# Graph network in one kernel: selection ahead of the sums, shorter lags, a longer degree ring

## The chip, the cores and the metric

The kernel runs on one core of a Trainium2 chip. The time is the device time of one execution in microseconds (us), from launch to end, as the median of several runs. Five engines with an instruction queue each work on it: TensorE (PE, matmuls), VectorE (DVE), ScalarE (ACT), GpSimd (POOL, here nearly only the issuer of indirect gathers) and SyncE (SP, transfers). They wait for each other by semaphores only.

## The reference

The graph has 100,000 nodes with 16 features and 50,000 edges, sorted by target (`dst`). Two residual parts follow each other:

```
h = relu(layernorm(x))
x = x + gcn4(h)        # norm = dinv[src]*w*dinv[dst]; deg counts a self loop of weight 2
                       # four layers 16-128-128-128-16: segment_sum(norm * (h@w)[src], dst) + b, relu between
h = relu(layernorm(x))
W_rel = w_comp @ V                                  # one 16x16 matrix for each of 90 edge types
e   = concat([h[src]@Ws.T, he@Ws.T, h[dst]@Ws.T]) @ Wa.T     # one number per edge
msg = einsum('ei,eio->eo', h[src], W_rel[type]) * e
x = x + segment_sum(msg, dst)
```

A segment sum is done on TensorE: for a tile of up to 128 edges, a one-hot matrix (which node of the block an edge goes to) times the gathered and weighted rows.

## The kernel before, in words

Nodes are cut in 160 blocks of 625 (125 partitions of 5 nodes). Layer 0, 1 and 2 go block by block: three tiles of edges each, so 480 gathers per layer. Layer 3 and the relation stage go by 40 groups of four blocks, with 11 tiles a group. There is no planner: each engine has a `step(t)` written by hand, and `run_steps` unrolls the first steps, loops over rounds of four with `Fori`, and unrolls the drain. `t.back(k)` is the block that entered k steps ago, so k is the lag of a piece of work; `slot` is the block's place in a round of four. `hold` is a wait with a nop behind it, so nothing later on that engine passes it. The stages in order:

1. **Setup.** VectorE centres x in ten chunks (`centred(k)`, L470 to L472), finds for each block where its edges start (`begin_i`), fills the slots, and at the end builds five column masks (L546) and weights (L549).
2. **Degree.** 40 batches of four blocks. VectorE's `onehot` (L693) waits until the matmuls of batch n - RING are done, TensorE's `step` (L752) waits until ScalarE has copied that batch's bank, ScalarE's `empty` (L667) copies. `finish(h)` (from L709) closes each of three sections; VectorE runs RING batches of the next section ahead of it. GpSimd has one memset (L642) here.
3. **Guards.** `general_path` is a branch that is not taken for this input. Ahead of each, SyncE clears the semaphores that the stage before has retired (L862), alone: 27, 25, 15 and 16 of them, while the other engines meet it at the next barrier.
4. **Layer 0** (`first_layer`). GpSimd first gathers three lists (L1150: targets, sources, weights of the group slots), then 480 tiles of rows (L1001). TensorE's step: sums of block t (L1242), turn of t-2 (L1270), hidden product of t-3 (L1278), next product of t-4 (L1289). ScalarE and VectorE copy that last result at t-5.
5. **Layers 1 and 2** (`wide_layer`): untouched by the change.
6. **Layer 3.** VectorE's `weighted(r)` waits for all 11 gathers of its group on one semaphore, then multiplies tiles 0 to 5 and 6 to 10 in two instructions (L1678); TensorE's first two blocks need only the first of these.
7. **Relation stage.** A step takes 3 tiles (2 in slot 3). For one step b:
   - TensorE turns the edge types into a row for each tile (L2063, tile `rl_p_t`);
   - ScalarE makes a one-hot of the type in two instructions, `Abs` (L1948) and `Relu` (L1951), tile `rl_typeT`;
   - TensorE *selects* each edge's matrix (L2072, tile `rl_p_w`, two buffers);
   - VectorE multiplies and reduces (`products`, L1970 to L1977), `messages` (L1983), `place` (L1991, tile `rl_msgx`);
   - ScalarE makes the one-hot of targets (`onehot`, L1931 and L1936, tile `rl_oh`);
   - TensorE *sums* (L2049, tile `rl_acc`, one bank for each pair of blocks);
   - after slots 1 and 3 VectorE ends a pair with `add_sums`, `join_sums` and `finish` (L2005, L2012, L2018), which frees the bank for the next round.

   In TensorE's step t stand the sums of t-3, the type turn of t, and the selection of t-1, in this order. The selection waits for `Relu` of t-1 and for `place` of t-3 (which frees its buffer); the sums wait for `place` of t-3 too. ScalarE's step t is: indices of t+3, scalars of t+1, `Abs` and `Relu` of t, one-hot of t-1.

Of the kernel before, what the change touches and what calls it, by code (L numbers as in the profile page):

```python
# [24 lines left out]
I32 = mybir.dt.int32  # L25
BF16 = mybir.dt.bfloat16
# [4 lines left out]
P = 128  # L31
N = 100000
E = 50000
C = 16
# [129 lines left out]
def build(nc, x, src, dst, edge_attr, edge_type, edge_weight, w0, b0, w1, b1, w2, b2, w3, b3,  # L164
          Ws, Wa, weight, w_comp, out):
    top = ExitStack()
    with top:
# [76 lines left out]
        TINY = float(np.finfo(np.float32).tiny)  # L244
        with ExitStack() as both_phases:
# [12 lines left out]
            with ExitStack() as ph:  # L258
# [22 lines left out]
                mask = t("mask", [P, COLS, G, NB], BF16)  # L281
# [49 lines left out]
                s_mask = sem("su_column_masks_ready")  # L331
                TAILS = 4 * 2 + 1
                dst_rows = dst.rearrange("(t p) -> t p", p=EP)
                with nc.Block() as block:
# [110 lines left out]
                    def _(dve):  # L445
# [21 lines left out]
                        def centred(k):  # L467
# [114 lines left out]
            RING = 2  # L582
            SECTIONS = ((0, 20), (20, 30), (30, BATCHES))
            with ExitStack() as ph:
# [54 lines left out]
                with nc.Block() as block:  # L639
                    @block.gpsimd  # L640
                    def _(pool):
                        pool.memset(scal[:, :, DI:DI + 2 * COLS], 0.0).then_inc(s_clear, 1)  # L642

# [11 lines left out]
                    def _(act):  # L655
# [9 lines left out]
                        def empty(b):  # L665
                            hold(act, s_mm, b.n + 1)
                            act.copy(deg_parts[:, bass.ds(b.n * GB, GB), :].rearrange("p b k -> p (b k)"),  # L667
                                     acc[0:BP, b.par, 0:GB * 3 * COLS]).then_inc(s_fin, 1)
# [11 lines left out]
                    def _(dve):  # L680
# [9 lines left out]
                        def onehot(b):  # L690
                            if b.from_(RING):
                                dve.wait_ge(s_mm, b.n - (RING - 1))
                            dve.tensor_tensor(  # L693
                                oh[:, b.par, :, :], nodes_h[:, :].rearrange("p (a n) -> p a n", a=1)
# [48 lines left out]
                    def _(pe):  # L743
                        pe.wait_ge(s_cut, 12)

                        def step(b):
# [3 lines left out]
                            for u in range(GB):  # L750
                                for g in range(G):
                                    mm = pe.matmul(acc[0:BP, b.par, u * 3 * COLS:(u + 1) * 3 * COLS],  # L752
                                                   oh[:, b.par, u * G + g, :],
# [53 lines left out]
        def general_path(name, width, target, before, after, tab=None, dots=False, flag=covered_i):  # L807
# [7 lines left out]
            with ExitStack() as ph:  # L815
# [42 lines left out]
                with nc.Block() as block:  # L858
                    @block.sync
                    def _(sp):  # L860
                        for finished in over:
                            sp.sem_clear(finished)  # L862
# [46 lines left out]
                    def _(pe):  # L909
                        with pe.If(uncovered(pe, flag)):  # L910
# [18 lines left out]
                    def _(dve):  # L929
# [1167 lines left out]
```

## Time and profile before

| | us |
|---|---|
| median of 3 runs | 3278.55 (3276.94 to 3280.29) |
| the profiled execution's own time | 3275.6 |
| its span | 3273.8 |
| setup, degree, guards: until layer 0's first work | 227.4 |
| layer 0, until layer 1's first work | 629.9 |
| layer 1 | 625.0 |
| layer 2 | 616.1 |
| layer 3 | 580.6 |
| relation stage | 594.8 |

Busy over the span: TensorE 80%, GpSimd 68%, VectorE 61%, ScalarE 43%. In the page's 40 slices TensorE's granted clock is 0.9 to full nearly everywhere, but 0.5 through layer 3. A time in a timeline row is when the instruction starts, then its length; in square brackets is how long its engine sat idle ahead of it, and what ended that. Rows of equal instructions that follow each other are merged; the end of merged TensorE rows is modelled. The span leaves 1.8 us of the execution's own time outside.

### The profile page before, as it was taken

Reading aid. Unit: us, or ns where it says so; the run is one execution under the profiler, and the core shown is the slowest. Engines: PE = TensorE matmul, PEld = TensorE weight load, DVE = VectorE, ACT = ScalarE, POOL = GpSimd, SP = SyncE. Lnnn points to the kernel's source line nnn. Section 1 sums busy time; section 2 is a strip of 40 time slices with the busy share of each in tenths; the row PEclk is TensorE's granted clock in tenths of the full one; section 3 lists DMA queues with packets and bytes.
Section 4 is the critical chain, followed back from the end, with each engine's and each line's share of the span. In section 5 each row is a group of like instructions: output and inputs, shape, how many; then the busy total and the mean of one; then the engine's idle time right before and its main releaser. Section 6 shows DMA issues by size and latency. Waiting matters only on the chain. (4 is left out here: it accounts for less than half of the span.)

```text
span 3273.8 us, 74997 instructions
## 1 busy us (share of the span) xinstructions
PE 2616.6 (80%) x17637; PEld 2409.5 (74%) x17637; DVE 1985.3 (61%) x4543; ACT 1423.2 (43%) x4289; POOL 2222.9 (68%) x2347
## 2 busy tenths in 40 slices
PE   1438888888799999997999999666665558888888
PEld 0438888888699999997999998665555546666666
DVE  8956555555576566654444444455555547777777
ACT  2104444444222222222222222355555538888887
POOL 1017777777577777766777777677777747777775
PEclk9999999999899999998999999755555559999999
DMA  6123333333587777875555555211111111111111
GB/s 110 26 62 79 93 93 89 93 93 93 161 235 220 222 226 224 223 207 144 148 148 151 149 150 145 74 20 19 19 19 19 19 18 17 18 18 17 18 19 17
DMA packets 281699, 320.67 MB, mean 98 GB/s; under 512 B 161994, under 2 KB 184365, under 8 KB 281581
## 3 DMA queue, kind: packets, MB, share of 16 engines
q1 hardware_dynamic: 180951, 191.04, 21.3%
q0 software_dynamic: 75120, 76.93, 12.9%
q10 hardware_dynamic: 25574, 52.09, 4.2%
q8 instruction: 20, 0.33, 0.0%
q14 instruction: 34, 0.28, 0.0%
HBM read 190.71 MB, written 129.92 MB: 98 GB/s over the span
## 5 line engine op out<-in xcount | busy, mean ns | idle before, releaser
L1001 POOL DMA_INDIRECT l_rows<-t,l_idx x960 | 914.0, 952 | 335.1 <-issue 268.2
L1472 DVE TENSOR_SCALAR l_oh<-l_nodes_by_column,l_scalars 127x365 f32<-127x365 f32 (+2 forms) x960 | 506.9, 583 | 546.4 <-PE l_p_sum L1524 539.3
L1524 PE MATMUL l_p_sum<-l_oh,l_rows 128*128 128x219 f32 (+5 forms) x3840 | 683.4, 327 | 46.6 <-DMA l_rows<-t,l_idx 29.4
L1524 PEld LDWEIGHTS l_p_sum<-l_oh,l_rows 128*128 128x128 f32 x3840 | 617.4, 192 | 104.4 <-issue 67.5
L1562 ACT ACTIVATE l_hiddenT<-l_p_sum 128x375 f32<-128x375 f32 (+1 forms) x640 | 241.5, 429 | 806.4 <-PE l_p_sum L1524 796.4
L1001 POOL DMA_INDIRECT l_rows<-y_narrow,l_idx x480 | 457.9, 954 | 146.3 <-issue 131.7
L1885 POOL DMA_INDIRECT rl_rows<-h_and_dot,rl_idx x440 | 415.2, 944 | 161.3 <-issue 110.1
L1754 PE MATMUL l_acc<-l_rowx,l_oh 128*125 128x80 f32 x1520 | 329.5, 417 | 239.8 <-DVE l_rowx L1678 213.3
L1634 POOL DMA_INDIRECT l_rows<-y_narrow,l_idx x440 | 417.2, 948 | 148.5 <-issue 133.8
L1754 PEld LDWEIGHTS l_acc<-l_rowx,l_oh 128*125 128x125 f32 x1520 | 322.2, 331 | 247.0 <-issue 247.0
L1534 PE MATMUL l_p_z<-W,l_hiddenT 128*125 128x128 f32 (+1 forms) x3200 | 393.7, 264 | 0.2
L1534 PEld LDWEIGHTS l_p_z<-W,l_hiddenT 128*125 128x125 f32 x3200 | 375.4, 189 | 0.4 <-issue 0.4
L2049 PE MATMUL rl_acc<-rl_msgx,rl_oh 128*125 128x160 f32 x1520 | 251.2, 314 | 71.5 <-DVE X L2018 52.0
L2049 PEld LDWEIGHTS rl_acc<-rl_msgx,rl_oh 128*125 128x125 f32 x1520 | 224.3, 195 | 109.3 <-issue 106.7
L1517 PE MATMUL l_p_sum<-ident,l_own 125*128 125x125 f32 x1600 | 230.8, 275 | 23.3 <-DMA l_own<-t 23.3
L2072 PE MATMUL rl_p_w<-Wr,rl_typeT 90*128 90x256 f32 x880 | 238.2, 405 | 1.2 <-ACT rl_typeT L1951 1.2
L1242 PE MATMUL l_acc<-l_rowx,l_oh 128*125 128x80 f32 x960 | 138.0, 281 | 114.8 <-DVE l_s L1209 81.0
L1242 PEld LDWEIGHTS l_acc<-l_rowx,l_oh 128*125 128x125 f32 x960 | 120.5, 193 | 135.4 <-issue 134.8
L1970 DVE TENSOR_TENSOR rl_prod<-rl_p_w,rl_rows 128x768 f32<-128x768 f32 (+1 forms) x160 | 142.0, 887 | 126.5 <-PE rl_p_w L2072 126.5
L1278 PE MATMUL l_p_hidden<-l_sumT,W0x 85*128 85x125 f32 x1600 | 212.4, 281 | 0.0
L1517 PEld LDWEIGHTS l_p_sum<-ident,l_own 125*128 125x128 f32 x1600 | 189.5, 150 | 23.6 <-issue 23.6
L1289 PE MATMUL l_p_z<-W,l_hiddenT 128*125 128x128 f32 x1600 | 204.7, 275 | 2.2 <-DVE l_post L1231 2.2
(225 smaller groups left out, 3701.4 us busy)
## 6 DMA issues: line engine op xcount, KB each, us to landing
l_own<-t SPq DMA_DIRECT2D x320, 280.0 KB
t<-l_post SPq DMA_DIRECT2D x160, 280.0 KB
t<-l_post ACTq DMA_DIRECT2D x160, 280.0 KB
l_rows<-t,l_idx POOLq DMA_INDIRECT x960
l_rows<-y_narrow,l_idx POOLq DMA_INDIRECT x920, 2.3
l_own<-t SPq DMA_DIRECT2D x320, 32.5 KB
rl_rows<-h_and_dot,rl_idx POOLq DMA_INDIRECT x440, 2.3
h_and_dot<-l_h SPq DMA_DIRECT2D x40, 166.0 KB
```

What stands on the lines that cost most here:

```text
L1001: pool.indirect_dma_start(out=rows[:, b.slot, g, :], out_offset=None, in_=tab, in_offset=bass.IndirectOffsetOnAxis(ap=idx[:, b.slot, g:g + ...
L1242: mm = pe.matmul(acc[0:BP, t.par, 0:BC], oh[:, t.slot, g, :], rowx[:, t.par, g, :], start=g == 0, stop=g == G - 1)
L1472: ins = dve.tensor_scalar(hot(b.par, g, 0, LIVE), nodes_cp[0:LIVE, :, lo // COLS:hi // COLS], sc[0:LIVE, b.slot, D0 + g:D0 + g + 1], sc[0: ...
L1517: pe.matmul(p_sum[:, b.par, k, at_c:at_c + BP], own[:, b.slot, c * H:(c + 1) * H], ident[0:BP, 0:BP], is_transpose=True, start=at_c == 0, ...
L1524: mm = pe.matmul(sum_bank(b.par, k, lo // COLS, hi // COLS), rows[:, b.slot, g, :], hot(b.par, g)[:, first:last, :], start=False, stop=g = ...
L1534: mm = pe.matmul(p_z[0:BP, b.par, c * F:(c + 1) * F], hidT[:, b.par, c, :], Wt[:, :], start=True, stop=True)
L1562: ins = act.activation(hidT[:, t.par, first:last, :], sum_bank(t.par, k), ACT.Relu, scale=2.0)
L1634: pool.indirect_dma_start(out=rows[:, r.slot, k, :], out_offset=None, in_=yn_tab, in_offset=bass.IndirectOffsetOnAxis(ap=idx[:, r.slot, k: ...
L1754: mm = pe.matmul(acc[0:BP, r.par, u * BC:(u + 1) * BC], oh[:, r.par, at:at + BP], rowx[:, r.par, k, :], start=k == held[0], stop=k == held ...
L1885: pool.indirect_dma_start(out=rows[:, b.slot, g, :], out_offset=None, in_=h_tab, in_offset=bass.IndirectOffsetOnAxis(ap=idx[:, b.slot, g:g ...
L2049: mm = pe.matmul(acc[0:BP, u // 2, u % 2 * 2 * BC:(u % 2 + 1) * 2 * BC], oh[:, b.slot, at:at + BP], msgx[:, b.par, k - lo, :, :].rearrange ...
L2072: mm = pe.matmul(p_w[:, b.par, g * C * C:(g + 1) * C * C], typT[:, b.par, g * P:(g + 1) * P], Wr[:, :], start=True, stop=True)
```

## The change

- **Setup:** the mean is no longer scaled by an instruction of its own; its factor moves into a fused subtraction. Mask and weight of a column become one instruction.
- **Degree:** RING 4 in place of 2 (one-hots and banks by `slot` in place of `par`). The gathers of the target and source lists move from the head of layer 0 to GpSimd's queue in this stage, into tiles that are allocated earlier.
- **Guards:** the clears are dealt out to SyncE, VectorE and TensorE.
- **Layer 0:** turn, hidden product, next product and the final copies each one step earlier (t-1, t-2, t-3, t-4), and in TensorE's and ScalarE's step the turn and its copy stand behind the hidden product and its activation.
- **Layer 3:** two semaphores for each ring slot, one for tiles 0 to 5 and one for tiles 6 to 10.
- **Relation stage:** in TensorE's step selection, turn, sums; VectorE ends a pair at `t.back(4)`.

The diff, cut to its core:

```diff
-                            c(dve.tensor_scalar(mean[:, :], mean[:, :], 1.0 / C, None, ALU.mult))
-                            dve.tensor_tensor(Y3[:, n, :], X3[:, n, :], spread(mean[:, :], BP, CH * COLS, C),
-                                              ALU.subtract).then_inc(s_cen, 1)
+                            dve.scalar_tensor_tensor(out=Y3[:, n, :], in0=spread(mean[:, :], BP, CH * COLS, C),
+                                                     scalar=-1.0 / C, in1=X3[:, n, :], op0=ALU.mult, op1=ALU.add
+                                                     ).then_inc(s_cen, 1)
...
                         for j in range(COLS):
-                            dve.tensor_scalar(mask[:, j, :, :], dc[:, :, :], float(j), None, ALU.is_equal
-                                              ).then_inc(s_mask, 1)
-                            dve.wait_ge(s_mask, j + 1)
-                            c(dve.tensor_tensor(scal[:, :, WC + j:WC + G * COLS:COLS].rearrange("p b g -> p g b"),
-                                                mask[:, j, :, :], w[:, :, :], ALU.mult))
+                            c(dve.scalar_tensor_tensor(out=scal[:, :, WC + j:WC + G * COLS:COLS].rearrange("p b g -> p g b"),
+                                                       in0=dc[:, :, :], scalar=float(j), in1=w[:, :, :],
+                                                       op0=ALU.is_equal, op1=ALU.mult))
...
-            RING = 2
+            RING = 4
...
                         pool.memset(scal[:, :, DI:DI + 2 * COLS], 0.0).then_inc(s_clear, 1)
+                        for tile, tab in ((lanes_room[0], dst_tab), (lanes_room[1], src_tab)):
+                            pool.indirect_dma_start(
...
-                        for finished in over:
+                        for finished in over[0::3]:
                             sp.sem_clear(finished)
...
-                            b = t.back(5)
+                            b = t.back(4)
...
-                        dve.wait_ge(s_g[r.slot], (r.round + 1) * 16 * GT)
-                        for lo, hi in ((0, FIRST_TILES), (FIRST_TILES, GT)):
+                        for piece, (lo, hi) in enumerate(PIECES):
                             n = hi - lo
+                            dve.wait_ge(s_g[r.slot][piece], (r.round + 1) * 16 * n)
...
-                        b, o = t.back(2), t.back(3)
+                        b, o = t.back(2), t.back(4)
```

TensorE's queue in the relation stage, the body of the loop before (L2049 sums, L2063 type turn, L2072 selection; one row stands for the two to six matmuls of a step):

```order
L2049 MATMUL rl_acc<-rl_msgx,rl_oh 125x160 x6
L133 REGISTER_ALU
L2063 ISA
L2063 MATMUL rl_p_t<-rl_types_half,rl_pick 90x384
L2072 MATMUL rl_p_w<-Wr,rl_typeT 128x256 x2
L2049 MATMUL rl_acc<-rl_msgx,rl_oh 125x160 x6
L2063 MATMUL rl_p_t<-rl_types_half,rl_pick 90x384
L133 REGISTER_ALU
L2072 MATMUL rl_p_w<-Wr,rl_typeT 128x256 x3
L2049 MATMUL rl_acc<-rl_msgx,rl_oh 125x160 x2
```

and the body of the same loop in the changed kernel (L2058 sums, L2080 type turn, L2072 selection):

```order
L2072 MATMUL rl_p_w<-Wr,rl_typeT 128x256 x2
L133 REGISTER_ALU
L2080 ISA
L2080 MATMUL rl_p_t<-rl_types_half,rl_pick 90x384
L133 ISA
L2058 MATMUL rl_acc<-rl_msgx,rl_oh 125x160 x6
L133 REGISTER_ALU
L2072 MATMUL rl_p_w<-Wr,rl_typeT 128x256 x3
L2080 MATMUL rl_p_t<-rl_types_half,rl_pick 90x384
L2058 MATMUL rl_acc<-rl_msgx,rl_oh 125x160 x6
```

Of each step the selection moved from behind the sums to the front, so that it no longer stands behind them; the type turn of the next step now stands behind the selection, and with it behind the `Relu` that the selection waits for.

GpSimd's queue at the head of layer 0, before:

```order
L1150 DMA l_lanes_dst<-dst_tailed,begin_i 40x1408
L1150 DMA l_lanes_src<-src_tailed,begin_i 40x1408
L1150 DMA l_post<-weight_tailed,begin_i 40x1408
L1001 DMA l_rows<-y_narrow,l_idx 128x16 x24
L1001 DMA l_rows<-y_narrow,l_idx 128x16 x3
```

and after (the two that left stand behind the memset of the degree stage now):

```order
L1156 DMA l_post<-weight_tailed,begin_i 40x1408
L1012 DMA l_rows<-y_narrow,l_idx 128x16 x24
L1012 DMA l_rows<-y_narrow,l_idx 128x16 x3
```

Two gathers fewer stand ahead of the first rows of layer 0.

## Rows read from the trace of the kernel before

**Rows 1.** Windows of layer 0 and of the relation stage: start:end, length, busy by engine.
```profile
core 0: us, PE busy (x) PEld busy (x) DVE busy (x) ACT busy (x) POOL busy (x), PEclk, DMA share, GB/s
...
227.00:857.00 630.00, 525.38 (x4395) 502.23 (x4395) 360.94 (x1308) 277.52 (x1047) 460.62 (x483) 0.99 0.32 90
...
2679.00:3273.80 594.80, 510.98 (x2560) 400.72 (x2560) 457.32 (x1040) 496.12 (x1242) 416.13 (x441) 0.96 0.13 18
```
**Rows 2.** Page, costliest groups, layer 0's gathers: count, busy us, mean ns, idle before.
```profile
L1001 POOL DMA_INDIRECT l_rows<-y_narrow,l_idx x480 | 457.9, 954 | 146.3 <-issue 131.7
```
**Rows 3.** Groups of VectorE's instructions in the setup, 0 to 88 us.
```profile
L549 DVE TENSOR_TENSOR scal<-su_mask,su_slots_w 128x480 f32<-128x480 bf16 x5 | 5.3, 1059 | 0.2
L546 DVE TENSOR_SCALAR su_mask<-su_dc 128x480 bf16<-128x480 f32 x5 | 2.0, 410 | 0.2
L471 DVE TENSOR_SCALAR su_mean<-su_mean 125x80 f32<-125x80 f32 x10 | 2.0, 205 | 0.3
```
**Rows 4.** Degree stage: the one-hots' group, then the timeline of its last section.
```profile
L693 DVE TENSOR_TENSOR dg_oh<-dg_nodes,dg_rows_of_slots 128x1500 bf16<-128x1500 bf16 x40 | 68.4, 1719 | 11.4 <-PE dg_acc L752 10.8 <-DVE half_root L728 0.3
...
188.89 3.35 DVE L693 TENSOR_TENSOR dg_oh<-dg_nodes,dg_rows_of_slots 128x1500 bf16<-128x1500 bf16 x2 [0.34 <-DVE half_root L728]
...
205.21 1.69 PE L752 MATMUL dg_acc<-dg_cut,dg_oh 128*125 x12 [0.22 <-issue]
...
207.32 0.37 DVE L709 TENSOR_TENSOR dg_left<-dg_parts 125x200 f32<-125x200 f32 x1 [2.47 <-ACT dg_parts L667]
```
**Rows 5.** Timeline, end of layer 0: last copy, and first work of layer 1.
```profile
850.88 0.56 DVE L1231 COPY l_post<-l_p_z 125x384 f32<-125x384 f32 x1 [1.77 <-PE l_p_z L1289]
...
857.30 0.38 ACT L1012 COPY l_idx<-src_slot 128x3 int32<-128x3 int32 x3 [5.94 <-PEq L858]
```
**Rows 6.** Line L752: instructions of TensorE's sequencer, ns min/median/max.
```profile
L752 PEldq FUSED_REGOPS  x432: 46/46/60, 110.5 to 206.5; - x144
```
**Rows 7.** Timeline, end of layer 3: VectorE takes up the last group's sums.
```profile
2662.99 0.49 DVE L1689 SCALAR_TENSOR_TENSOR l_own_and_sum<-Y,l_acc 125x320 f32<-125x320 f32 x1 [0.63 <-PE l_acc L1754]
```
**Rows 8.** Relation stage, chain of waits: start us, us, what.
```profile
2702.10 1.87 PE rl_acc L2049 x12
...
2889.86 1.87 PE rl_acc L2049 x12
2903.94 1.87 PE rl_acc L2049 x12
...
3249.86 1.87 PE rl_acc L2049 x12
```
**Rows 9.** Timeline of one group in the relation stage, TensorE and ScalarE.
```profile
2902.64 0.58 ACT L1948 ACTIVATE rl_typeT<-rl_p_t,part 90x384 f32<-90x384 f32 x1
...
2905.74 0.36 PE L2063 MATMUL rl_p_t<-rl_types_half,rl_pick 40*90 40x384 bf16 x1
2906.02 1.56 PE L2072 MATMUL rl_p_w<-Wr,rl_typeT 90*128 90x256 f32 x6
2906.24 0.58 ACT L1948 ACTIVATE rl_typeT<-rl_p_t,part 90x384 f32<-90x384 f32 x1 [0.95 <-PE rl_p_t L2063]
2906.91 0.61 ACT L1951 ACTIVATE rl_typeT<-rl_typeT,ones 90x384 f32<-90x384 f32 x1
2907.42 0.71 PE L2049 MATMUL rl_acc<-rl_msgx,rl_oh 128*125 128x160 f32 x4
2909.61 0.57 ACT L1948 ACTIVATE rl_typeT<-rl_p_t,part 90x384 f32<-90x384 f32 x1
2911.24 1.59 PE L2049 MATMUL rl_acc<-rl_msgx,rl_oh 128*125 128x160 f32 x10 [1.33 <-DVE X L2018]
```
**Rows 10.** Window inside one fall of the clock.
```profile
2882.00:2885.00 3.00, 3.00 (x11) 2.43 (x10) 2.01 (x5) 1.73 (x5) 2.39 (x3) 0.50 0.30 60
```
**Rows 11.** Timeline of the relation stage's start, at the lower clock.
```profile
2686.39 0.61 ACT L1951 ACTIVATE rl_typeT<-rl_typeT,ones 90x384 f32<-90x384 f32 x1
...
2687.15 2.90 PE L2072 MATMUL rl_p_w<-Wr,rl_typeT 90*128 90x256 f32 x6 [1.21 <-ACT rl_typeT L1951]
```

More of the change, by code:

```diff
@@ L909, in _ @@
                     def _(pe):
+                        for finished in over[2::3]:
+                            pe.sem_clear(finished)
                         with pe.If(uncovered(pe, flag)):
@@ L929, in _ @@
                     def _(dve):
+                        for finished in over[1::3]:
+                            dve.sem_clear(finished)
                         with dve.If(uncovered(dve, flag)):
@@ L1245, in step @@
                             b = t.back(2)
+                            if b.has():
+                                hold(pe, s_tc, b.n + 1)
+                                if b.from_(1):
+                                    hold(pe, s_act, b.n)
+                                for c in range(COLS):
+                                    mm = pe.matmul(p_hid[:, c * P:c * P + BP], W0x[:, c * H:(c + 1) * H],
+                                                   sumT[:, b.par, :], start=True, stop=True)
+                                mm.then_inc(s_hid, 1)
+                            b = t.back(1)
                             if b.has():
@@ L1291, in step @@
                                 mm.then_inc(s_z, 1)
-                        run_steps(pe, step, drain=4, head=4 * UNROLL)
+                        run_steps(pe, step, drain=3, head=4 * UNROLL)
                     @block.scalar
@@ L1322, in step @@
                             b = t.back(2)
+                            if b.has():
+                                hold(act, s_hid, b.n + 1)
+                                if b.from_(2):
+                                    hold(act, s_z, b.n - 1)
+                                act.activation(hidT[:, b.par, :, :], chunks(p_hid), ACT.Relu).then_inc(s_act, 1)
+                            b = t.back(1)
                             if b.has():
@@ L1346, in _ @@
                         stage(Step(0, 0))
-                        run_steps(act, step, ahead=1, drain=5, head=4 * UNROLL)
+                        run_steps(act, step, ahead=1, drain=4, head=4 * UNROLL)
                     @block.sync
@@ L1363, in build @@
         first_layer("l0")
+        listed.close()
         def wide_layer(name, tab, Wt, y_out):
@@ L2034, in step @@
                             finish(o)
-                    run_steps(dve, step, drain=3)
+                    run_steps(dve, step, drain=4)
                 @block.tensor
@@ L2074, in step @@
                             mm.then_inc(s_w, 1)
+                        if t.has():
+                            n = tiles_of(t)[2]
+                            if t.from_(2):
+                                hold(pe, s_tc, t.n - 1)
+                            lo, hi, n = tiles_of(t)
+                            pe.matmul(p_t[0:R, t.par, 0:n * P], pick[:, bass.ds(t.round, 1)].broadcast_to([GROUPS, R]),
+                                      types_h[:, lo * P:hi * P], start=True, stop=True).then_inc(s_tt, 1)
+                        if t.back(3).has():
+                            sums(t.back(3))
                     pe.wait_ge(s_gf, 2)
```

64 lines of the change are left out of this document (22 added, 42 removed).

## The prediction

> **What bounds the kernel now.** The windows by stage come first [rows 1]. In layer 0 GpSimd issues 483 gathers and is busy for 460.6 of 630 us, and yet it sets the pace: its group shows 954 ns for one gather and 131.7 us of "issue" idle for 480 of them [rows 2], so a gather takes 0.95 + 0.27 = 1.22 us of its queue, and 480 take 589 us. The other 14.6 us of its idle are waits for others, and what is left of the 630 is head and drain. So inside layers 0 and 3 a shorter lag gives nothing; only their ends can. In the degree stage VectorE alternates with TensorE: 68.4 us of one-hots and 10.8 us of waits for TensorE's matmuls [rows 4].
>
> The relation stage is no gather-bound stage, though nearly: 11 gathers at layer 0's 1.22 to 1.25 us would be 13.4 to 13.7 us a group (416.13 us busy for 441 of them [rows 1]), and the chain of waits repeats after 2903.94 - 2889.86 = 14.08 us [rows 8]. From 2702.10 to 3249.86 are 38 groups, 547.76 us, 14.41 each: 38 times 14.08 would be 535.0, so 12.7 us come from something rarer. The clock tells what: 0.96 over the stage [rows 1], and 0.50 inside one stretch of 3 us [rows 10]. Eight such falls lie between the two rows, so one costs 12.7/8 = 1.59 us; a ninth lies behind them. The fall shown begins under the sums x10, which TensorE starts, once a group, after its longest idle time, 1.33 us [rows 9].
>
> What sets the 14.08? ScalarE's `Abs` starts at 2902.64, 2906.24 and 2909.61, steps of 3.60 and 3.37 us; the other two steps are then 14.08 - 6.97 = 7.11. Only the first holds a wait, 0.95 us for the type turn [rows 9]. That turn stands in TensorE's queue behind 12 sums (they start at 2903.94, the turn at 2905.74), which wait for `place`. ScalarE's own work is 14.08 - 0.95 = 13.13 a group.
>
> **The change, part by part.** All times are in the profiled execution's own time, 3275.6 us (span 3273.8, 1.8 outside), 2.95 below the median of 3278.55.
>
> *Setup.* The ten scalings of the mean are 205 ns each [rows 3]. Some chunks wait for their load or for ScalarE and can't hand the gain on; I take seven of ten, 1.4 us. The five masks are 2.0 us. The fused instruction is not in the trace: if it costs what the weight costs now (1059 ns), the masks vanish whole; if as little as a mask (410), another 3.3 us go; if twice the weight's, 3.3 us are lost. I take the first, as it writes the same tile: 2.0. Together 3.4, bounds -2 to 7.
>
> *Degree.* With four banks VectorE is held no more by the matmuls of two batches ago. Before the last section, whose first one-hots start at 188.89, 32 of 40 have gone; I give that part 0.8 of 10.8 = 8.6 us of waits. Against it two more one-hots run ahead, 2 x 1.72 = 3.4. So the row moves to 188.89 - 8.6 + 3.4 = 183.7. Six one-hots are left instead of eight. The first is there after 1.72 + 0.2; TensorE then needs 1.69 + 0.22 = 1.91 us a batch [rows 4], more than VectorE's 1.72, so 6 x 1.91 = 11.5 us; the copy behind the last is 207.32 - 206.90 = 0.42. Sum 197.5 instead of 207.32. I take 9.5. If TensorE's 1.91 is the pace from the start, about 30 x 0.19 = 5.7 of the waits stay: 4. Not more than 10.8. The two gathers that come here lie beside all of this, on an engine with one memset; if that cover were gone, they would cost the 2.5 us that they save in layer 0.
>
> *Layer 0.* Two gathers less ahead of its first rows: 2 x 1.22, about 2.5 us, all on the path, since GpSimd paces the stage. The drain is one step shorter: the last copy and the wait ahead of it, 0.56 + 1.77 = 2.3 [rows 5]. Together 4.8; bounds 2.5 (the drain's matmuls only close up) to 6. The new order of turn and product moves nothing while GpSimd sets the pace.
>
> *Clears.* Before, 27, 25, 15 and 16 in a row; the longest share is now 9, 9, 5 and 6, so 54 fewer. No row shows one. The nearest is a register instruction of TensorE's sequencer, 46 ns [rows 6], which gives 2.5. From above: the engines waited 5.94 us at the boundary with 25 clears [rows 5]; if nothing but clears filled it, one is 0.24 and the gain 13. From below: nothing, if the barrier itself is the time. I take 3, near the row.
>
> *Layer 3.* GpSimd paces it. Only at its end can VectorE multiply the last group's first six tiles while the last five are gathered. The wait for the sums there is 0.63 us [rows 7]; it and as much again for the multiplication make 1.2, bounds 0 to 2.
>
> *Relation stage.* The selection leads now. It waits for `Relu`, and the next turn stands behind it, so a loop closes: `Abs` start to `Relu` end 2907.52 - 2906.24 = 1.28; 0.15 until the selection starts [rows 11]; three tiles of selection 2907.42 - 2906.02 = 1.40; turn start to `Abs` start 0.50 [rows 9]. That is 3.33 us a step. Where the 12 sums stand between a turn and its selection the step is 0.28 (the turn) + 1.80 + 1.40 = 3.48. ScalarE's own steps are 2.65, 3.37 and 7.11 for two. The larger in each: 3.33 + 3.48 + 7.11 = 13.92, over GpSimd's 13.7. So 0.16 x 38 = 6.1 us from the loop. In the waits: TensorE idles while `Abs` and `Relu` run, 0.50 + 1.28 + 0.15 = 1.93 from turn to selection, less what stands between, the turn 0.28 and the sums, at least 0.71. Its longest idle time is 0.94 us where it was 1.33. I take it that the clock then stays up, and nine falls of 1.59 go: 14.3. The ending of a pair one step later gives VectorE room and holds a bank longer; its next use is two steps off, so it costs nothing; if it does, it is one wait of 0.31 us a pair, some 25 us, which I hold for unlikely.
>
> Against it stands the start. Layer 3 leaves the clock at 0.50, and there six selections take 2.90 [rows 11] instead of 1.56, and now in the loop: 1.28 + 0.15 + 2.83 + 0.70 = 4.96 us a step instead of 3.6. I take three such steps, 4 us; bounds 2 and 8. Net 6.1 + 14.3 - 4 = 16.4, bounds -2 and 24.
>
> The sum: 3.4 + 9.5 + 4.8 + 3 + 1.2 + 16.4 = 38.3. 3275.6 - 38.3 = 3237.3, and on the median's footing 3240.
>
> **The rivals.**
>
> *The falls stay* as frequent as now: TensorE still idles nearly a microsecond, now in every step and not once a group, and 1.33 us were enough in only nine of 40 groups, so idle time alone doesn't decide. Then 14.3 of the gain go: 3254. The Trainium skill, "TensorE: Matmul & The Clock Gate", section "A second HAM failure mode: psum-queue depth-cycling", says that frequent short idles between groups of matmuls make the clock go back and forth. By it the falls are as many or more; by the row of the longest idle they vanish. The traced falls speak for both, so the case keeps its chance of 0.2.
>
> *It doesn't do what it says.* The loop's ends are longer than their rows (each hand-over above is one row), the relation stage stays at 14.41 a group, and the degree stage gives 4: 38.3 - 16.4 - 5.5 = 16.4, so 3262. For it: the new loop is only 1% below the old period.
>
> *Slower: the clock falls in every group.* The place is the wait for `Relu` that each step now has on TensorE. 39 falls of 1.59 are 62 us on a base of 3240 without any: 3302. It decides against the kernel from 38.3/1.59 = 24 falls on, in 40 groups. Against it: the same engine stood longer before in one piece, and three of four groups went without.
>
> **How the numbers follow.** The forecast 0.6, falls stay 0.2, not doing what it says 0.11, a fall in every group 0.04, and 0.05 for what I don't see, near no change. About 0.2%, 6.6 us, is what a measurement of this kernel can tell from no change. Faster: 0.6 + 0.2 + 0.11 and a little of the rest, 0.92; same 0.04; slower 0.04. The range: below, the degree, clears and start of the relation stage at their good ends, 14 us: 3226. Above, the second rival, 3263.
>
> **What would show it.** The relation stage: period 13.9 in the chain; a clock of 0.99; the selection's wait on `Relu`, under 1 us, in place of the wait for `X` ahead of the sums x10. Degree: no wait of the one-hots on TensorE, and the last section's L709 instruction (moved by a few lines) some 13 us earlier, setup's 3.4 among them. Layer 0: first rows 2.5 us sooner after its start. Boundaries: shorter by 1 us with 25 clears. It is wrong if falls are still there by the handful, if the chain repeats after 14.1 or more, or if ScalarE waits as long for the turn as now.

## The result, and the profile after

The changed kernel took 3255.81 us (median of 4 runs, 3250.16 to 3262.34); the kernel before took 3277.74 beside it (3276.76 to 3280.29). The ratio is 0.9932, with a 95% interval of 0.9914 to 0.995. So it is 22 us faster, where 38 were forecast and 3240 was the predicted time. In a second set of runs, below, the same kernel took 3250.59 (0.9905; 0.989 to 0.992). Both times lie in the stated range, but nearer to the price of the first rival (3254) than to 3240, so the time alone doesn't say which mechanism held; the stages do. The runs of this set lie up to 12 us apart, those of before 4 (in a later set, with 13 runs, 11): that spread turned out to be part of the answer.

The profiled execution was the slowest of the four, 3262.3 us with a span of 3260.5. Split where ScalarE starts each stage's first work (the last column is the second trace of the same kernel, from experiment 3; its execution took 3253.06 us):

| stage | before | after | measured | forecast | second trace |
|---|---|---|---|---|---|
| setup | 88.7 | 85.5 | -3.2 | -3.4 | -4.7 |
| degree and its boundary | 138.6 | 130.7 | -7.9 | -9.5 | -7.8 |
| layer 0 | 629.9 | 638.8 | **+8.9** | -4.8 | -4.6 |
| layer 1 | 625.0 | 626.1 | +1.1 | 0 | -1.3 |
| layer 2 | 616.1 | 616.7 | +0.6 | 0 | **+11.8** |
| layer 3 | 580.6 | 580.5 | -0.1 | -1.2 | -2.6 |
| relation stage | 594.8 | 582.2 | -12.6 | -16.4 | -13.4 |
| all clears (within the rows above) | | | about 0 | -3 | |

**The relation stage.** Its window, below layer 0's (columns: TensorE, weight loads, VectorE, ScalarE, GpSimd busy, then the clock):

```profile
216.20:855.00 638.80, 544.48 (x4395) 521.68 (x4395) 361.20 (x1308) 260.29 (x1048) 459.31 (x481) 0.98 0.31 88
2678.30:3260.50 582.20, 510.53 (x2560) 386.23 (x2560) 468.96 (x1040) 497.76 (x1242) 417.13 (x441) 0.98 0.13 18
```

What is left below 1.00 is the start, which still has layer 3's level, and the end. Of the nine falls in between [rows 8, 10] none is there. But the chain of waits repeats more slowly than forecast:

```profile
2776.39 1.55 PE rl_p_w L2072 x6
...
3198.22 1.55 PE rl_p_w L2072 x6
```

Thirty groups lie between these two rows: 421.83 / 30 = 14.06 us a group, against 14.08 before and 13.92 in the forecast. One group on TensorE and ScalarE shows why; these rows answer to [rows 9]:

```profile
2887.35 0.58 ACT L1957 ACTIVATE rl_typeT<-rl_p_t,part 90x384 f32<-90x384 f32 x1
2888.02 0.62 ACT L1960 ACTIVATE rl_typeT<-rl_typeT,ones 90x384 f32<-90x384 f32 x1
...
2890.86 0.58 ACT L1957 ACTIVATE rl_typeT<-rl_p_t,part 90x384 f32<-90x384 f32 x1 [0.85 <-PE rl_p_t L2080]
...
2894.37 0.58 ACT L1957 ACTIVATE rl_typeT<-rl_p_t,part 90x384 f32<-90x384 f32 x1
```
```profile
2888.89 1.53 PE L2072 MATMUL rl_p_w<-Wr,rl_typeT 90*128 90x256 f32 x6 [0.36 <-ACT rl_typeT L1960]
2890.35 0.36 PE L2080 MATMUL rl_p_t<-rl_types_half,rl_pick 40*90 40x384 bf16 x1
2890.64 1.90 PE L2058 MATMUL rl_acc<-rl_msgx,rl_oh 128*125 128x160 f32 x12
2892.39 1.53 PE L2072 MATMUL rl_p_w<-Wr,rl_typeT 90*128 90x256 f32 x6
2893.86 0.36 PE L2080 MATMUL rl_p_t<-rl_types_half,rl_pick 40*90 40x384 bf16 x1
2894.14 0.81 PE L2058 MATMUL rl_acc<-rl_msgx,rl_oh 128*125 128x160 f32 x4
2895.90 1.53 PE L2072 MATMUL rl_p_w<-Wr,rl_typeT 90*128 90x256 f32 x6 [0.95 <-ACT rl_typeT L1960]
```

The loop is the forecast one, `Abs`, `Relu`, selection, turn, `Abs`. Its step is 2890.86 - 2887.35 = 3.51 us and not 3.33: the selection starts 0.25 after the end of `Relu` (2888.64) and not 0.15, and it lasts 1.46 until the turn, not 1.40. From the start of `Abs` to the end of `Relu` it takes 1.29 (1.28 forecast), from the turn to `Abs` 0.51 (0.50). The next step, with 12 sums in it, is 3.51 too (3.48 forecast), and in both traces of this kernel every group but the first takes 13.95 to 14.09 us. TensorE's longest idle time is 0.95 us; 0.94 was forecast.

**Layer 0** loses in one place. GpSimd's queue waits for indices from 250 to 275 us; these are its rows with such a wait, of one to a block:

```profile
250.14 0.95 POOL L1012 DMA_INDIRECT l_rows<-y_narrow,l_idx  x1 [1.07 <-ACT l_idx L1023]
256.91 0.95 POOL L1012 DMA_INDIRECT l_rows<-y_narrow,l_idx  x1 [3.25 <-ACT l_idx L1023]
263.59 0.95 POOL L1012 DMA_INDIRECT l_rows<-y_narrow,l_idx  x1 [3.20 <-ACT l_idx L1023]
270.10 0.94 POOL L1012 DMA_INDIRECT l_rows<-y_narrow,l_idx  x1 [3.06 <-ACT l_idx L1023]
```

Over the whole stage its waits for `l_idx` are 17.9 us, 13.3 more than before (4.6). The cause stands on TensorE, here the six matmuls of a block's sums:

```profile
263.76 1.39 PE L1248 MATMUL l_acc<-l_rowx,l_oh 128*125 128x80 f32 x6
...
270.41 1.39 PE L1248 MATMUL l_acc<-l_rowx,l_oh 128*125 128x80 f32 x6
...
276.15 1.25 PE L1248 MATMUL l_acc<-l_rowx,l_oh 128*125 128x80 f32 x6
...
279.69 0.78 PE L1248 MATMUL l_acc<-l_rowx,l_oh 128*125 128x80 f32 x6
```

Until 276 us a matmul takes nearly twice what it takes later, and a block of layer 0 then fills TensorE for 6.7 us, while GpSimd needs 3 x 1.25 = 3.75. The clock column reads 1.00 all this time, but it has nothing to read there: the first entry of the trace's record of the clock is a rise to 1.00 at 277.1 us, just where the slow matmuls end. The kernel before has the same slow matmuls at its head, but they end some 16 us earlier, and its first entry, again a rise, stands at 260.4:

```profile
254.72 1.39 PE L1242 MATMUL l_acc<-l_rowx,l_oh 128*125 128x80 f32 x6
...
260.85 0.78 PE L1242 MATMUL l_acc<-l_rowx,l_oh 128*125 128x80 f32 x6
```

The slow blocks are five there and ten here. In the other traces, too, the first rise falls together with the last slow block, and experiment 7 has a slow stretch that the record covers, at 0.50. So the head runs at the lower level of the clock, 1.2 GHz where 2.4 is full. Whether the new lags made ten of five, or chance, the first two experiments were to tell.

**Degree.** The one-hots' waits for TensorE fell from 10.8 to 2.8 us [rows 4]:

```profile
L700 DVE TENSOR_TENSOR dg_oh<-dg_nodes,dg_rows_of_slots 128x1500 bf16<-128x1500 bf16 x40 | 66.4, 1712 | 3.6 <-PE dg_acc L759 2.8 <-DVE half_root L735 0.3
```
```profile
181.89 9.88 DVE L700 TENSOR_TENSOR dg_oh<-dg_nodes,dg_rows_of_slots 128x1500 bf16<-128x1500 bf16 x6
...
196.37 0.37 DVE L716 TENSOR_TENSOR dg_left<-dg_parts 125x200 f32<-125x200 f32 x1 [4.61 <-ACT dg_parts L674]
```

The row that stood at 207.32 stands at 196.37; 3.2 us of that is setup's, 7.75 the stage's. In the setup, the instruction that makes mask and weight at once takes what the weight alone took (1059 ns [rows 3]):

```profile
L550 DVE SCALAR_TENSOR_TENSOR scal<-su_dc,su_slots_w 128x480 f32<-128x480 f32 x5 | 5.3, 1066 | 0.2
```

### The profile page after: what moved, and what is told of

The parts are those of the page before. It is cut to its first block and busy times, and to the rows that moved or that the text cites. A ratio compares the mean times of both kernels' runs of the same rounds, so it can differ in the third digit from the quotient of the medians.

```text
span 3260.5 us, 75003 instructions
## 1 busy us (share of the span) xinstructions
PE 2645.9 (81%) x17637; PEld 2417.9 (74%) x17637; DVE 1993.0 (61%) x4528; ACT 1408.2 (43%) x4289; POOL 2228.1 (68%) x2347
## 3 DMA queue, kind: packets, MB, share of 16 engines
q0 software_dynamic: 75120, 76.93, 12.6%
## 5 line engine op out<-in xcount | busy, mean ns | idle before, releaser
L1762 PE MATMUL l_acc<-l_rowx,l_oh 128*125 128x80 f32 x1520 | 339.1, 419 | 227.7 <-DVE l_rowx L1686 201.2
L1762 PEld LDWEIGHTS l_acc<-l_rowx,l_oh 128*125 128x125 f32 x1520 | 324.9, 329 | 241.7 <-issue 241.7
L2072 PE MATMUL rl_p_w<-Wr,rl_typeT 90*128 90x256 f32 x880 | 233.3, 399 | 60.6 <-ACT rl_typeT L1960 51.1
L1333 ACT ACTIVATE l_hiddenT<-l_p_hidden 128x625 f32<-128x625 f32 x160 | 111.0, 694 | 336.9 <-PE l_p_hidden L1257 336.9
L2058 PE MATMUL rl_acc<-rl_msgx,rl_oh 128*125 128x160 f32 x1520 | 249.6, 311 | 0.0
L2072 PEld LDWEIGHTS rl_p_w<-Wr,rl_typeT 90*128 90x128 f32 x880 | 157.0, 193 | 105.4 <-issue 86.8
L2058 PEld LDWEIGHTS rl_acc<-rl_msgx,rl_oh 128*125 128x125 f32 x1520 | 211.1, 188 | 25.3 <-issue 20.6
L1248 PE MATMUL l_acc<-l_rowx,l_oh 128*125 128x80 f32 x960 | 141.7, 287 | 105.5 <-DVE l_s L1215 74.4
L1257 PE MATMUL l_p_hidden<-l_sumT,W0x 85*128 85x125 f32 x1600 | 220.8, 287 | 0.1
L1248 PEld LDWEIGHTS l_acc<-l_rowx,l_oh 128*125 128x125 f32 x960 | 125.3, 200 | 124.7 <-issue 123.7
L1295 PE MATMUL l_p_z<-W,l_hiddenT 128*125 128x128 f32 x1600 | 212.0, 282 | 1.7 <-DVE l_post L1237 1.7
```

The source lines that it names most:

```text
L1248: mm = pe.matmul(acc[0:BP, t.par, 0:BC], oh[:, t.slot, g, :], rowx[:, t.par, g, :], start=g == 0, stop=g == G - 1)
L1762: mm = pe.matmul(acc[0:BP, r.par, u * BC:(u + 1) * BC], oh[:, r.par, at:at + BP], rowx[:, r.par, k, :], start=k == held[0], stop=k == held ...
L2058: mm = pe.matmul(acc[0:BP, u // 2, u % 2 * 2 * BC:(u % 2 + 1) * 2 * BC], oh[:, b.slot, at:at + BP], msgx[:, b.par, k - lo, :, :].rearrange ...
L2072: mm = pe.matmul(p_w[:, b.par, g * C * C:(g + 1) * C * C], typT[:, b.par, g * P:(g + 1) * P], Wr[:, :], start=True, stop=True)
```

## The experiments

Stage times in this section are read from one trace each, split as above.

**1. The changed kernel with layer 0's old lags and order.**

TensorE has turn, hidden product and next product of t-2, t-3 and t-4 again, in this order, and ScalarE and VectorE follow. The lines of the final copies and of TensorE's drain:

```diff
-                            b = t.back(4)
+                            b = t.back(5)
...
-                        run_steps(pe, step, drain=3, head=4 * UNROLL)
+                        run_steps(pe, step, drain=4, head=4 * UNROLL)
```

> The changed kernel with layer 0's lags and order of before (turn of t-2, hidden product of t-3, next product of t-4); the two moved gathers stay moved. Layer 0 took 638.8 us in the changed kernel's trace and 629.9 before. Theory A: the shorter lags cost it at its head, where the matmuls run at half speed (six of 1.52 us) until about 275 us: each block then closes a chain TensorE - ScalarE - TensorE of 6.75 us, GpSimd waits 13 us more for indices, and the head takes 11 to 13 us longer, of which the two gathers hide 2.5. So here layer 0 takes 629.9 - 2.5 = 627.4 us, the whole is 11 us faster than the changed kernel, about 3245, and its runs lie within 4 us of each other instead of 12. Rival B: the gathers moved to the degree stage make the head late (their casts come earlier and lie beside the first blocks): then layer 0 stays at 638 and the whole at 3256. Rival C: the clock's falls in layer 0 (5 against 3) are the loss: then half of it comes back, 3251.

It took 3254.1 us (3252.26 to 3256.25), beside 3282.53 of before: 0.9911 (0.9891 to 0.9931). Layer 0 took 629.1 us, so the long head is gone, at six slow blocks. The total is no better than the changed kernel's, though, where theory A has it 11 us lower: its ratio overlaps with 0.9905 and 0.9932. B falls (the moved gathers were there), and so does C: the clock falls five times in this layer 0 too, four times in the 625.3 us of experiment 3, and three times in the 629.9 of before. It suggests that the profiled execution was not the usual one.

**2. Layer 0's change alone.** The same edit the other way, in the kernel before.

> The kernel before with nothing but the changed lags and order of layer 0 (its three gathers at the head stay). Theory A (shorter lags lengthen the head at the low speed of the matmuls): layer 0 takes 629.9 + 11 = 641 us, less 2.3 for the shorter drain, and the whole is 9 to 12 us slower than before, 3288. The forecast's own step (only the drain is shorter): 2.3 us faster, 3275. Rival: the loss in the changed kernel came from the lags and the moved gathers together: then between 0 and 5 us slower.

3282.06 us against 3282.53, a ratio of 0.9996 (0.9986 to 1.0007), ten runs. Layer 0 took 628.4 us, 1.5 less than before. So the lags are not what lengthens the head, and theory A is wrong. The times don't show the forecast's own step, 2.3 us for the shorter drain; the trace does: from the start of the last gather to the end of the last copy 14.7 us pass, where it was 16.8.

**3. The changed kernel once more,** for a second trace.

> The changed kernel once more, unchanged, for a second trace of it and more times. In its first trace layer 0 took 638.8 us: its sums stayed at 1.39 us and over until 275, ten blocks, where the kernels with the same layer 0 (turn first: until 256, six blocks; layer 0's change alone: until 261, five blocks) took 629.6 and 628.4. Theory A: when TensorE reaches full speed in layer 0's head differs between executions, whatever the lags, and it is worth up to 10 us: here layer 0 takes 625 to 632 us in most executions, the trace shows five or six slow blocks, and the times spread over 10 us with a middle near 3254. Rival B: the ten slow blocks belong to this kernel: layer 0 takes 638 again.

3250.59 us (3243.84 to 3253.06), 0.9905 (0.989 to 0.992). Layer 0 took **625.3** us, 4.6 less than before, where 4.8 had been forecast. The sums were fast from 246 on, after five slow blocks (first rise of the clock at 243.3). It is the same program as the one with 638.8 us. Across the traces of this case the slow blocks number:

| kernel | lags of layer 0 | slow blocks | layer 0, us |
|---|---|---|---|
| before | old | 5 | 629.9 |
| changed, first trace | new | 10 | 638.8 |
| changed, second trace | new | 5 | 625.3 |
| experiment 1 | old | 6 | 629.1 |
| experiment 2 | new | 5 | 628.4 |
| experiment 4 | old | 7 | 634.8 |
| experiment 5 | old | 5 | 631.9 |
| experiment 6 | new | 6 | 629.6 |
| experiment 6, again | new | 5 | 626.4 |
| experiment 8 (3.7 us of it its clears) | old | 6 | 634.5 |

Seven slow blocks occur with the old lags, ten once with the new. What makes the clock rise after five blocks or after ten is not visible in these traces. What the change does to layer 0 can be read apart from it: the first gather starts 1.95 us into the stage in each trace with the moved gathers, 4.41 without, and from the start of the last gather to the end of the last copy 14.7 to 15.3 us pass with the new lags, 16.6 to 17.0 with the old. That is 2.5 and some 2.0 us. In this second trace layer 2 took 627.9 us with two stretches of 20 us at 0.50 of the clock; but for experiment 4's (626.0, with 14 and 20 us at 0.50) all others took 615.5 to 619.5. Such stretches, 11 us for two of them, account for much of the spread of the totals.

**4. Only VectorE's later ending of a pair,** in the kernel before.

```diff
-                        b, o = t.back(2), t.back(3)
+                        b, o = t.back(2), t.back(4)
...
-                    run_steps(dve, step, drain=3)
+                    run_steps(dve, step, drain=4)
```

> The kernel before with nothing but VectorE's ending of a pair one step later in the relation stage; TensorE's order stays sums, turn, selection. The new order alone made the stage 130 us longer, the two together 12.5 us shorter. Theory A: in the old order the later ending takes add, join and finish (0.32 + 0.33 + 0.31 us) off the place that the sums wait for, so the 1.33 us idle time ahead of the ten sums shrinks below 1 us, falls of the clock go and the stage takes 575 to 585 us, 10 to 18 less than before. Rival B: the bank is free later and the first sums of the next round wait for it: 0 to 10 us longer than before. Rival C: the later ending is only what the new order needs, and does nothing by itself: within 2 us of before.

The median is 3262.32 us, 0.9944 (0.9929 to 0.9959), and the relation stage took **575.4** us. This one line takes 19.4 us off the stage, more than the two edits together (12.6). Theory A has the stage's time right, and in part the way: the wait ahead of the ten sums did not fall below 1 us. The chain:

```profile
2865.18 1.59 PE rl_acc L2049 x10
2878.99 1.59 PE rl_acc L2049 x10
```

A group takes 13.81 us where it took 14.08, which over 36 groups is 9.5 us. The wait ahead of the ten sums is now for `place` and 1.20 us long, and the clock falls in four groups and not nine; at the 1.57 us that a group with a fall takes longer, the five make 7.9:

```profile
2949.66 1.59 PE L2049 MATMUL rl_acc<-rl_msgx,rl_oh 128*125 128x160 f32 x10 [1.20 <-DVE rl_msgx L1991]
```

So once the pair is ended later, the new order on TensorE, as the changed kernel has it, costs the stage 6.8 us (582.2 against 575.4): some 4 at the start and 4 in the groups (14.06 against 13.81, with the falls gone), less 1.4 at the end.

**5. Only TensorE's new order,** pairs still ended at t-3.

```diff
                     def step(t):
-                        if t.back(3).has():
-                            sums(t.back(3))
...
+                        if t.back(3).has():
+                            sums(t.back(3))
                     pe.wait_ge(s_gf, 2)
```

> The kernel before with the relation stage's order in TensorE's step alone (selection, turn, sums), pairs still ended by VectorE at t-3. Theory A: the order alone ends the long idle time ahead of the ten sums, so the nine falls of the clock go and the relation stage takes 582 us as in the changed kernel: 12 us less than before, 3266. Rival B: the ending of a pair one step later is what takes that wait away (VectorE's place stood behind add, join and finish); then falls stay, and the relation stage takes 590 to 595 us, 0 to 5 less than before.

3414.93 us, 1.0407 (1.0384 to 1.043): 132 us slower; the stage took 724.5 us. Neither theory had this. In its trace VectorE waits in the middle of a step, ahead of `place`, and TensorE then waits for `place`:

```profile
3013.30 0.32 DVE L2005 TENSOR_TENSOR rl_d_times_sum<-rl_acc,dst_dots 125x160 f32<-125x160 f32 x1 [3.28 <-PE rl_acc L2049]
...
3013.90 0.65 DVE L1991 TENSOR_TENSOR rl_msgx<-rl_p_w,rl_scalars 128x480 f32<-128x480 f32 x1
...
3014.69 1.53 PE L2063 MATMUL rl_p_w<-Wr,rl_typeT 90*128 90x256 f32 x6 [1.57 <-DVE rl_msgx L1991]
```

`add_sums` of t-3 needs TensorE's sums of t-3, which now stand behind the selection of t-1; and the next selection needs the `place` that stands behind `add_sums`. A group takes 17.1 us, or 20.3. The clock is 0.86 over the stage, with some 45 falls. So the later ending is not an addition to the new order: without it the order loses 130 us.

**6. The other order: turn, selection, sums,** in the changed kernel.

```diff
                     def step(t):
+                        if t.has():
+                            ...                # the type turn of t
                         b = t.back(1)
                         if b.has():
                             ...                # the selection of t-1
-                        if t.has():
-                            ...
                         if t.back(3).has():
                             sums(t.back(3))
```

> The changed kernel with the relation stage's order in TensorE's step turn, selection, sums instead of selection, turn, sums. In the changed kernel the relation stage repeats after 14.06 us in half of its groups, with ScalarE waiting 0.85 us once a group for the type turn, and after 13.76 us in the others. Theory A: the loop Relu - selection - turn - Abs sets the 14.06 (3.51 a step); with the turn ahead of the selection it is open, every group takes GpSimd's 11 x 1.25 = 13.75, 20 groups gain 0.3 us and the slow start some 4 us more: 8 to 10 us less than the changed kernel, about 3247, the relation stage 573 us. Rival B: the selection behind the turn no longer covers TensorE's long wait, the clock falls again in one group of four: 582 - 8 + 12 = 586 us, the whole 3260. Rival C: the rest of the 14.06 is ScalarE's own work (13.13 and waits elsewhere): no difference within 2 us.

3234.53 us, 0.986 (0.9833 to 0.9887), and the relation stage took **562.4** us, 20 less than in the changed kernel. GpSimd's queue shows the end of it: there is no wait of more than 0.32 us in all 440 gathers, and eleven take 13.72 to 13.75 us in every group.

```profile
2901.36 0.94 POOL L1894 DMA_INDIRECT rl_rows<-h_and_dot,rl_idx  x1 [0.30 <-issue]
2902.61 0.94 POOL L1894 DMA_INDIRECT rl_rows<-h_and_dot,rl_idx  x1 [0.30 <-issue]
```
```profile
2899.62 1.53 PE L2079 MATMUL rl_p_w<-Wr,rl_typeT 90*128 90x256 f32 x6 [0.34 <-ACT rl_typeT L1960]
...
2906.81 1.53 PE L2079 MATMUL rl_p_w<-Wr,rl_typeT 90*128 90x256 f32 x6 [0.55 <-ACT rl_typeT L1960]
```

Theory A is right in kind and too small: it said 8 to 10 us and 573. It had read GpSimd's stretches of 13.75 us in the changed kernel as groups that go at that pace. They were GpSimd catching up after a wait, while TensorE's rows repeat after 14.06 in all thirty groups. So 40 groups gained 0.33, 13 us, and the start some 7 more. B is out: the clock falls in no group here, and in one group in the second trace. A second run of this kernel gave 0.9847 (0.9829 to 0.9865), 3227.16 us; its expectation was:

> The kernel with the order turn, selection, sums again, beside the next one on the same chip. 3229 to 3236, ratio to before about 0.986, its runs up to 14 us apart since the time at which TensorE gets fast in layer 0's head differs.

**7. Unread matmuls ahead of layer 0 and of the relation stage,** on top of experiment 6. Their output is overwritten before anyone reads that bank.

```diff
+                            if t.static and t.n in (0, 1, 2):
+                                for _ in range((32, 8, 8)[t.n]):
+                                    pe.matmul(p_z[0:BP, 0, 0:H], ident[:, 0:BP], ident[:, :], start=True, stop=True)
                             if t.has():
                                 hold(pe, s_oh, t.n + 1)
...
+                    for _ in range(24):
+                        pe.matmul(p_w[:, 0, 0:P], ident[:, :], ident[:, :], start=True, stop=True)
                     pe.wait_ge(s_gf, 2)
```

> The changed kernel with the order turn, selection, sums (as in the run of that order), and with matmuls of the identity that nothing reads: 32, 8 and 8 of them ahead of the sums of blocks 0, 1 and 2 of layer 0, and 24 ahead of the relation stage, where TensorE idles for data. Theory A (the slow matmuls of layer 0's head come from TensorE standing idle before and between its first blocks): its sums take 0.8 us from the first or second block on, GpSimd waits for no index, layer 0 takes 625 to 626 us instead of 629.6, and runs lie within 5 us of each other instead of 14; the whole is 3 to 6 us less than with that order alone. Rival B: TensorE is slow for some other reason in the head (the stage's first blocks): the extra matmuls then delay the head by their own time or change nothing, 0 to 8 us more.

3225.02 us (3223.53 to 3227.44), 0.9835 (0.9822 to 0.9849); layer 0 took 624.8 us. The sums of the first two blocks were fast at once:

```profile
217.22 9.22 PE L1245 MATMUL l_p_z<-ident 128*125 128x128 f32 x64 [20.45 <-PEq L865]
226.28 0.78 PE L1251 MATMUL l_acc<-l_rowx,l_oh 128*125 128x80 f32 x6
...
228.68 0.78 PE L1251 MATMUL l_acc<-l_rowx,l_oh 128*125 128x80 f32 x6
...
233.03 0.85 PE L1251 MATMUL l_acc<-l_rowx,l_oh 128*125 128x80 f32 x6 [1.60 <-DVE l_s L1215]
...
237.43 1.51 PE L1251 MATMUL l_acc<-l_rowx,l_oh 128*125 128x80 f32 x6 [1.17 <-DVE l_s L1215]
```

Behind the wait of 1.60 us the speed is lost again until 248, and here the clock's column covers the loss (windows before, in and after it):

```profile
222.00:234.00 12.00, 10.39 (x96) 10.23 (x95) 5.49 (x17) 1.23 (x9) 9.26 (x10) 1.00 0.10 7
235.50:245.00 9.50, 8.33 (x42) 7.70 (x40) 3.22 (x13) 3.27 (x13) 7.37 (x8) 0.50 0.12 10
247.00:255.00 8.00, 8.00 (x74) 7.62 (x73) 4.41 (x16) 5.02 (x18) 6.17 (x7) 1.00 0.36 88
```

So with 9.2 us of matmuls in place of idle time the clock is up before the first block, and two slow blocks are what is left. Why the head of the first trace stays slow to 277, with TensorE busy from 240 on, this does not explain. The 24 matmuls ahead of the relation stage bring the clock up 4.6 us into it, where experiment 6 has 19.8, and yet the stage took 561.8 us against 562.4: GpSimd sets its pace. Both kernels once more on one chip, this one with

> The same with the unread matmuls ahead of layer 0 and of the relation stage again. Theory A: they keep the head of layer 0 from its slow outcome: 3223 to 3228, 4 to 9 us less than the kernel beside it, all runs within 6 us. Rival B: the difference between the two was one of chips and chance: equal within 2 us.

gave 3225.92 us, 0.9843 (0.9829 to 0.9856), beside 3227.16 and 0.9847. Four of its five runs lie within 1.4 us of each other and one at 3235.0; of the kernel beside it four within 5 us and one at 3240.3. The medians are equal within their uncertainty, so the gain of the unread matmuls is not shown; the first comparison had different chips. Both beat the kernel before, 3278.53 in that set, and by their ratios the changed kernel (0.9932 and 0.9905) too.

**8. Clears three times.** In the kernel before:

```diff
                         for finished in over:
-                            sp.sem_clear(finished)
+                            for _ in range(3):
+                                sp.sem_clear(finished)
```

> The kernel before with every clear of a semaphore at the four guards done three times by SyncE: 166 more clears, 54, 50, 30 and 32 at the four boundaries. Theory A: a clear costs what the forecast took, 46 to 55 ns of the path; then the boundary behind layer 0 (851.44 to 857.30, 5.86 us) grows by 50 x 0.05 = 2.5 us and the whole by 8. Rival B: the clears run while the boundary waits for something else (its barrier, code, or the stores landing), as the changed kernel with 16 fewer at that place and 6.18 us suggests: then the boundaries stay within 0.5 us and the whole within 2.

3291.89 us, 1.0035 (1.002 to 1.005), 13 us more. From the last work of one stage to the first of the next, the boundaries went from 11.46, 5.86, 6.62, 5.84 and 5.21 us to 11.63, 9.52, 8.93, 8.01 and 7.08. The first of the five, ahead of layer 0, holds no clears; the 27, 25, 15 and 16 stand in the other four, so the boundary of [rows 5] has 27 and not 25. Those four grew by 10.0 us for 166 clears, 60 ns each. The one behind layer 0:

```profile
853.31 0.56 DVE L1232 COPY l_post<-l_p_z 125x384 f32<-125x384 f32 x1 [1.62 <-PE l_p_z L1290]
863.42 1.27 DVE L1503 COPY l_nodes_by_column<-nodes 128x625 f32<-128x625 f32 x1 [9.55 <-PEq L858]
```

Theory A's price holds. But the changed kernel, with 54 fewer in a row on SyncE, has boundaries of 11.25, 6.18, 6.46, 5.87 and 5.17: 0.06 us less in all. The traces tell where the gain went, as they record each clear. Behind layer 0, before (L862) and in the changed kernel (SyncE, TensorE, VectorE: count, ns min/median/max, first and last start):

```profile
L862 SPq EVENT_SEMAPHORE_RANGE_CLEAR  x27: 25/29/39, 854.5 to 856.0; - x27
L869 SPq EVENT_SEMAPHORE_RANGE_CLEAR  x9: 25/29/39, 852.4 to 852.9; - x9
L918 PEldq EVENT_SEMAPHORE_RANGE_CLEAR  x9: 56/56/63, 852.5 to 853.6; - x9
L940 DVEq EVENT_SEMAPHORE_RANGE_CLEAR  x9: 54/54/60, 852.5 to 853.1; - x9
```

On SyncE one clear follows the other after 57 ns, on TensorE after some 115 (129 in this list). So the longest list of the four boundaries went from 4.7 us in all (SyncE's) to 3.1 (TensorE's), and not by 54 clears. From the barrier ahead of a guard to the one behind it, the four took 9.45 us before and 8.84 now, 0.6 less. The way from the last work to that first barrier, in which the last stores land, took 13.80 and now 14.54, and at one boundary it differs by 1.1 us between the two traces of the changed kernel. So 0.6 us were gained and the stores of this trace hid them.

## Why the prediction went as it did

- **Setup: right.** 3.2 us measured (4.7 in the second trace), 3.4 forecast, and the choice that the fused instruction costs what the weight costs now held: 1066 ns against 1059.
- **Degree: right in kind, 1.75 us too large.** The step that was mis-sized is the waits ahead of the last section. I gave them 8.6 us and took the row to 183.7, or 180.5 with setup's share; it stands at 181.89. TensorE still holds VectorE 2.8 us.
- **Layer 0: both terms right, and one left out.** The two gathers gave 2.5 us and the drain some 2.0, as forecast (2.5 and 2.3). The forecast left out that this stage's head runs at the lower clock and that the time at which this ends varies: 4.8 us less were forecast, 4.6 less came in the second trace, 8.9 more in the first. That the second agrees so closely is in part luck, as both its head and that of before had five slow blocks. The sentence that failed is that the new order "moves nothing while GpSimd sets the pace": with ten blocks of 6.7 us at the head GpSimd does not set it. I had read the stage by its mean, and not its head apart.
- **Clears: wrong.** The price of a clear on SyncE was about right (46 ns taken, 57 to 60 measured), but the step from price to gain failed: it took a clear on TensorE to cost the same, where it costs twice as much. 0.6 us came of the 3. The trace of before had the clears' own rows, so the price needn't have been guessed from [rows 6].
- **Layer 3: right, and hidden in the first trace.** The idle time ahead of the row in [rows 7] fell from 0.63 to 0.21 us and is no wait for sums now, and VectorE reaches that row 8.09 us after it takes up the last gathered tiles, where it was 9.08. The stage then lost as much in its gathers (951 ns, where they took 948). In the other traces of the changed layer 3 the stage takes 578.0 to 579.8 us, and 580.6 to 582.7 in those of the old one without added clears.
- **Relation stage: the falls right, the loop mis-sized, the pair's ending set aside wrongly.** The falls went, all nine, some 14 us as forecast, and with them the first rival. The loop was named rightly. Its step without the twelve sums was priced 0.18 us too low, 0.10 of it in the hand-over from `Relu` to the selection, which was taken from a single row at the lower clock, and 0.06 in the selection. So it gave 0.02 us a group and not 0.16, some 5 us less: 14.06 is hardly under the 14.1 that the prediction itself gave as a sign of being wrong, and of the second rival this half came true. The start, up to the thirteenth `Abs`, cost 4.5 us where 4 were taken (its slow steps last 4.87 to 4.95 us, 4.96 forecast); 2 us less at the end, which nobody had forecast, went against it. And the prediction held that the later ending of a pair costs nothing and gave it no gain either. Alone it was worth 19 us, and the new order alone cost 130. So the gain was credited to the order, and it is the ending that earned it.
- The rest is spread: +1.1 and +0.6 us in layers 1 and 2, which the change doesn't touch.

The Trainium skill, "TensorE: Matmul & The Clock Gate", section "A second HAM failure mode: psum-queue depth-cycling", expects that frequent short idles make the clock go back and forth. The trace of the changed kernel doesn't agree: it idles 0.95 and 0.36 us in each group and shows no fall between its start and its end. With 1.20 us once a group there were four falls, with 1.33 nine, and with 1.57 twice a group in experiment 5, where the trace agrees, some 45. In experiment 6, with seven waits of 1.1 to 1.20 us, there was none, and in its second trace, with two of 1.33 and 1.36, one. The falls grow with the longest wait; that the wait is their cause was not tested apart from the order.

## What to carry to other kernels

Where an order of work on one engine is changed, write down the loop that each step closes through the other engines, and try its neighbours too. With a pair ended at t-4, the three orders of the same three pieces (sums first, selection first, turn first) gave a stage of 575, 582 and 562 us; with a pair ended at t-3, the first two gave 595 and 725. The difference was only what stood between a result and the wait for it. Read the first blocks of a stage apart from its mean. And when a bundle of edits gains, run each alone: here one changed number, `t.back(4)`, was worth more than all the relation stage's edits together.

## What the runs showed of the hardware

- At the head of layer 0 six matmuls took 1.39 to 1.52 us, and 0.78 later, while the column of the granted clock read 1.00. The record of the clock has its first entry, a rise, where they get fast (277.1 and 260.4 us): ahead of a first entry the column says nothing, and only the durations tell the level.
- The time of that rise differed between executions of one program by some 30 us (243 and 277), and layer 0 by 13 us.
- A clear of a semaphore takes 57 ns of SyncE's queue (27 in 1.53 us) and twice that of TensorE's (27 in 3.1 us).
